# First pass of a four-layer graph network: turned rows are copied out of PSUM by VectorE instead of ScalarE

## The chip, the cores and the metric

The kernel runs on one core of a Trainium2 chip. The metric is the device time of one launch in microseconds, as the median of several runs. TensorE (PE in the profile) multiplies matrices and transposes, and writes its results to PSUM; VectorE (DVE), ScalarE (ACT) and GpSimd (POOL) work element by element; SyncE (SP) and GpSimd issue the transfers. Each engine works off its own list of instructions in order and waits on semaphores for the others.

## What is computed

Rows of 64 numbers for 100000 nodes, and 25000 edges sorted by destination, go through four graph layers, each with a residual and a layer norm behind it. Cut to its core:

```python
x = _layernorm(x + attention_layer(x, edge_attr_16[:20000], src, dst))     # softmax over each node's edges
x = _layernorm(x + sage_layers(x, src, dst))                               # three layers, below
x = _layernorm(x + gru_rounds(x, edge_attr_4, src, dst))                   # two rounds, below
x = _layernorm(x + message_layer(x, edge_attr_32, src, dst))

# sage_layers, for i in 0, 1, 2
agg = segment_sum(x[src], dst) / degree
h = relu(layer_norm(agg @ w_l[i] + b_l[i] + x @ w_r[i], gamma[i], beta[i]))
x = h + (x @ w_res + b_res if i == 0 else x)                               # behind the last: x @ w_fc + b_fc

# gru_rounds, for t in 0, 1
a = segment_sum(concat(hv[src], hv[dst], e) @ W_msg[t] + b_msg[t], dst)
r, z = sigmoid(gates of a and hv)
n = tanh(i_n + r * h_n)
hv = (1 - z) * n + z * hv
```

(The sketch leaves out which layer uses how many of the edges.) Nearly all nodes get no message, since there are 25000 edges for 100000 nodes. For those every layer depends on the node's own row alone.

## The kernel before

The kernel treats two kinds of tiles. A node tile holds 1024 nodes' rows, and its whole way through the four layers is done as if it had no edges (98 tiles, in batches of two). An edge tile holds 1024 edges (25 tiles), worked on in pairs. Nine passes go over the edge tiles: first `src`, then `d0` to `d5`, `d6a` and `d6b`. The pass `src` takes the rows of the edges' source nodes through all layers as if they had no messages, and stores what it has after each of six levels to tables in HBM. The later passes gather from them. The node batches are spread over the passes `src` to `d6a` as filling.

Rows come in with a row for each partition, are turned by TensorE (features on the partitions, 512 columns of two halves), and stay turned. For the tables they have to be turned back. That is `turn_out` (L472): four transposes write the 128x512 tile to the PSUM bank PB of that tile. Then the bank is copied to the buffer `rows_o` in SBUF, and SP stores it (`store_level`, L1432). In the pass `src` this happens at levels 1 to 5 for each tile; level 6 takes another way (`row_scaled`, L1011).

The order of the work is written out by hand in `take_turns`, and is the same on TensorE, ScalarE and VectorE. In `src` one step is a loop iteration over four edge tiles, as two pairs, and two node batches. A pair has ten rounds, a node batch nine. Edge rounds and node rounds alternate, and the edge round comes right behind the node round of the same kind: node's layer 1, edge's layer 1, node's layer 2, and so on. The last round of a pair is merged with the first of the next. Each round is a generator step (`yield`) in the function `chain`, which each engine has once.

The rounds that matter here, as `src` has them:

- A layer round (levels 1, 2, 3). TensorE turns the pair's rows out (L477), makes the centred product in the bank PA (L492), then the variance: a matmul of ScalarE's squares (L483) that writes to PB, the bank of the turned rows. ScalarE squares (L719) and takes the reciprocal root (L721). VectorE scales (L987) and has three or four more operations (L1019, L1024, L1028 or L1030).
- A gate round (levels 4, 5). TensorE turns the rows out (L477), makes the gates r in PA and z in PB (L492) and n in PA (L516). ScalarE has the sigmoids (L726, L728) and the tanh (L730). VectorE has L1038, then, behind the tanh, L1047, L1051, L1055 and in the second round L1060.

On ScalarE, `rows_out` (L745, the copy is L750) stands at the head of these rounds. It waits for the turned rows and for the store of the level before. In the gate rounds TensorE's product of r waits for the copies by name (`rows_out4`, `rows_out5`). In the layer rounds nothing names them on TensorE; there the variance waits for ScalarE's squares, which come behind the copies in ScalarE's list.

PA and PB have two banks for the two tiles of a pair and two for a node batch.

Of the kernel before, what the change touches and what calls it, by code (L numbers as in the profile page):

```python
# [35 lines left out]
B = 4  # L36
M = 2
# [5 lines left out]
def build(nc, a, out):  # L43
# [18 lines left out]
    chain = (["turned_in", "x_in"] + norm(0) + sage(0) + sage(1) + sage(2) + norm(4) + gru(0) + gru(1)  # L62
             + ["summed"] + norm(5))
# [23 lines left out]
    NODES = {ph: f"nodes_{ph}" for ph, (_, batches) in STEP.items() if batches}  # L87
# [8 lines left out]
    is_nodes = lambda ph: ph.startswith("nodes_")  # L96
# [45 lines left out]
    with ExitStack() as ctx:  # L142
# [9 lines left out]
        S = {k: sem(k) for k in count}  # L152
# [52 lines left out]
        PA, PB = banks("PA"), banks("PB")  # L205
# [119 lines left out]
        def each_step(eng, ph, edge_rounds, node_rounds=None, peel=False, fresh=lambda: None):  # L325

            size = STEP[ph][0] * B
            if peel:
                take_turns(ph, 0, edge_rounds, node_rounds, fresh)
            with eng.Fori(size if peel else 0, TE - size, size) as t:  # L330
                take_turns(ph, t, edge_rounds, node_rounds, fresh)
            take_turns(ph, TE - 1, edge_rounds, node_rounds, fresh, last=True)
# [17 lines left out]
        def wait(eng, ph, stage, t, b):  # L350

            k = kind(ph, stage)
            if is_nodes(ph):
                eng.wait_ge(S[k], node_place(ph, t, NODE_INC * M * turns[ph, k])
                            + NODE_INC * (turn[ph, stage] * M + b - B + 1))
            else:
                eng.wait_ge(S[k], t * turns[ph, k] + (base[ph, k] + turns[ph, k] * (b // 2 * 2)
                                                      + turn[ph, stage] * pair_size(t) + b % 2 + 1))
# [29 lines left out]
        def wait_stored(eng, ph, t, b, k):  # L388

            if is_nodes(ph):  # L390
                eng.wait_ge(stored[b], node_place(ph, t, 16) + 1)
            else:
                eng.wait_ge(stored[b], t * (4 * STORES.get(ph, 0)) + (before(STORES, ph, b) + 16 * k + 1))
# [33 lines left out]
        def _(pe):  # L427
# [52 lines left out]
            def variance(ph, t, bs, l):  # L480
                for b in bs:
                    wait(pe, ph, f"squared{l}", t, b)
                    mm(PB[b][:, :], mean_block[:, :], R[b][:, :], start=True, stop=True)\  # L483
                        .then_inc(sem_of(ph, "variance"), per(ph))

# [210 lines left out]
        def _(act):  # L696
# [48 lines left out]
            def rows_out(ph, t, bs, level, k):  # L745

                for b in bs:
                    wait(act, ph, f"turned_out{level}", t, b)
                    wait_stored(act, ph, t, b, k)
                    fn(rows_o[b][:, :], PB[b][:, :], ACT.Copy).then_inc(sem_of(ph, "rows_out"), per(ph))  # L750
# [11 lines left out]
            turn_back(16)  # L762
            act.wait_ge(prep_dve, 4)

            def chain(ph, t, bs, saving):
                def out_of(level):
                    if saving:
                        rows_out(ph, t, bs, level, level - 1)
                bank = PB if is_nodes(ph) else PA
                per_tile(ph, t, bs, "x_in", ["turned_in"], lambda b: fn(X[b][:, :], bank[b][:, :], ACT.Copy))  # L770
                if not is_nodes(ph):
                    yield
                norm_of(ph, t, bs, 0)
                yield
                for i in range(3):
                    out_of(1 + i)
                    norm_of(ph, t, bs, 1 + i)
                    yield
                norm_of(ph, t, bs, 4)
                yield  # L780
                for r in range(2):
                    out_of(4 + r)
                    gates(ph, t, bs, r, False)
                    yield
                if is_nodes(ph):
                    norm_of(ph, t, bs, 5)
                    yield
                    row_norm(ph, t, bs)
                else:
                    row_squares(ph, t, bs, "row_product", PA)  # L790
                    yield
                    row_rstd(ph, t, bs)
                yield

            def nodes_of(ph):
                return lambda t: chain(NODES[ph], t, range(B, B + M), False)

            def fresh():
                tables["loaded"] = None

            each_step(act, "src", lambda t, bs: chain("src", t, bs, True), nodes_of("src"), fresh=fresh)

            def edge_inputs(ph, t, bs, dst):
                per_tile(ph, t, bs, "src_in", ["turned_in"], lambda b: fn(XS[b][:, :], PA[b][:, :], ACT.Copy))
# [102 lines left out]
        def _(dve):  # L907
# [107 lines left out]
            def sage_layer(ph, t, bs, i):  # L1015
                for b in bs:
                    norm_of(ph, t, [b], 1 + i, Z)
                    wait(dve, ph, f"normed{1 + i}", t, b)
                    v.tensor_scalar(Z[b][:, :], Z[b][:, :], bcol[f"g{i}"], bcol[f"be{i}"], ALU.mult, ALU.add)\  # L1019
                        .then_inc(sem_of(ph, "scaled_norm"), per(ph))  # L1020

                    wait(dve, ph, f"scaled_norm{i}", t, b)
                    if i == 0:
                        v.tensor_scalar(Z[b][:, :], Z[b][:, :], 0.0, bcol["bres"], ALU.max, ALU.add)\  # L1024
                            .then_inc(sem_of(ph, "relu"), per(ph))
                        wait(dve, ph, "relu", t, b)
                        wait(dve, ph, "residual_mm", t, b)
                        op = v.tensor_tensor(Y[b][:, :], PB[b][:, :], Z[b][:, :], ALU.add)  # L1028
                    else:
                        op = v.scalar_tensor_tensor(Y[b][:, :], Z[b][:, :], 0.0, Y[b][:, :], ALU.max, ALU.add)  # L1030
                    op.then_inc(sem_of(ph, "added"), per(ph))

            def gates(ph, t, bs, r, msg):
                st = X if r == 0 else Y
                tmp = Y if r == 0 else W
                for b in bs:
                    wait(dve, ph, f"gate_n{r}", t, b)
                    v.scalar_tensor_tensor(R[b][:, :], PA[b][:, :], bcol[f"hh_n{r}"], R[b][:, :], ALU.add, ALU.mult)\  # L1038
                        .then_inc(sem_of(ph, "reset"), per(ph))
                    if msg:  # L1040
                        wait(dve, ph, f"reset{r}", t, b)
                        v.tensor_tensor(R[b][:, :], PB[b][:, :], R[b][:, :], ALU.add)\
                            .then_inc(sem_of(ph, "reset_sum"), per(ph))

                for b in bs:
                    wait(dve, ph, f"tanh{r}", t, b)
                    v.tensor_tensor(tmp[b][:, :], st[b][:, :], R[b][:, :], ALU.subtract)\  # L1047
                        .then_inc(sem_of(ph, "diff"), per(ph))
                for b in bs:
                    wait(dve, ph, f"diff{r}", t, b)  # L1050
                    v.tensor_tensor(tmp[b][:, :], tmp[b][:, :], Z[b][:, :], ALU.mult)\  # L1051
                        .then_inc(sem_of(ph, "scaled"), per(ph))
                for b in bs:
                    wait(dve, ph, f"scaled{r}", t, b)
                    v.tensor_tensor(Y[b][:, :], tmp[b][:, :], R[b][:, :], ALU.add)\  # L1055
                        .then_inc(sem_of(ph, "hidden"), per(ph))
                if r == 1:
                    for b in bs:
                        wait(dve, ph, "hidden1", t, b)
                        v.tensor_tensor(Y[b][:, :], Y[b][:, :], X[b][:, :], ALU.add)\  # L1060
                            .then_inc(sem_of(ph, "summed"), per(ph))

            def chain(ph, t, bs):
                if not is_nodes(ph):
                    yield
                norm_of(ph, t, bs, 0, X)
                yield
                for i in range(3):
                    sage_layer(ph, t, bs, i)
                    yield  # L1070
                norm_of(ph, t, bs, 4, X)
                yield
                for r in range(2):
                    gates(ph, t, bs, r, False)
                    yield
                if is_nodes(ph):
                    norm_of(ph, t, bs, 5, X)
                    yield
                    row_norm(ph, t, bs, 0, lambda b: wait_stored(dve, ph, t, b, 0))
                else:  # L1080
                    row_sums(ph, t, bs)
                    yield
                    row_scaled(ph, t, bs, PA, lambda b: wait_stored(dve, ph, t, b, 5))
                yield

            def nodes_of(ph):
                return lambda t: chain(NODES[ph], t, range(B, B + M))
# [655 lines left out]
```

## Time and profile before

| | |
|---|---|
| median of 3 runs | 5076.3 us (5075.84 to 5077.25) |
| the profiled execution | 5064.72 us, of which the span is 5062.9 us |
| TensorE matmul / weight load | 3992.9 us (79%) / 1896.2 us (37%) |
| VectorE, ScalarE, GpSimd | 3144.8 us (62%), 2668.3 us (53%), 2488.1 us (49%) |
| mean granted clock of TensorE | 0.915 of full speed |
| all copies of turned rows by ScalarE | 275, 151.6 us; 125 of them in the first pass |

The first pass lies between about 94 and 1268 us of the span. In the rows below, times are microseconds from the span's start; an engine name is followed by the line of the kernel, the operation, the tiles written and read (buffer numbers left out), their shapes and the count. A bracket at the end is the time for which the engine had been idle, and what ended that. PEclk is the clock that TensorE was granted, as a share of 2.4 GHz; 0.50 is 1.2 GHz. A matmul in fp32 shows as two instructions.

### The profile page before, as it was taken

The page shows a single profiled execution, that of the slowest core. Times are in us where ns is not written, and L with a number is a line of the kernel's source. Part 1 is how long each engine was busy: PE and PEld are TensorE (multiplying, and loading weights), DVE is VectorE, ACT ScalarE, POOL GpSimd, SP SyncE. Part 2 cuts the span into 40 slices and gives each one's busy share as a digit, 9 for nine tenths or more (in the row PEclk, how much of TensorE's full clock was granted, in tenths as well). Part 3 has the DMA queues.
Part 4 walks back from the last instruction along what each step waited for, and adds up shares of the span by engine and source line. Part 5 has one row for each costly group of instructions (what it writes and reads, how often), then busy time and mean ns, then how long its engine had stood idle before and what let it go on. Part 6 is the DMA issues. An engine that isn't in the chain of part 4 may idle for free.

```text
span 5062.9 us, 54139 instructions
## 1 busy us (share of the span) xinstructions
PE 3992.9 (79%) x11433; PEld 1896.2 (37%) x11433; DVE 3144.8 (62%) x4618; ACT 2668.3 (53%) x3962; POOL 2488.1 (49%) x2768
## 2 busy tenths in 40 slices
PE   4888888898777877776988879978887788788631
PEld 2434434443333333333434434434443334344431
DVE  3766766666777777765767767755565555555431
ACT  2666666666566665663545556644444444455300
POOL 5243243334777666306746746444414343177376
PEclk9999999999999989998999999999999899899865
DMA  4211111111222323218956635433323333144431
GB/s 57 49 58 47 52 56 46 56 46 42 73 73 67 78 53 77 72 33 112 159 100 160 156 103 157 146 82 91 103 80 87 81 104 95 51 108 110 133 103 43
DMA packets 615025, 430.46 MB, mean 85 GB/s; under 512 B 429039, under 2 KB 431769, under 8 KB 614839
## 3 DMA queue, kind: packets, MB, share of 16 engines
q1 hardware_dynamic: 462409, 360.73, 24.0%
q0 software_dynamic: 76800, 64.99, 8.0%
q10 hardware_dynamic: 75650, 3.08, 1.6%
q14 instruction: 129, 1.06, 0.1%
q8 instruction: 37, 0.61, 0.0%
HBM read 252.17 MB, written 180.01 MB: 85 GB/s over the span
## 4 chain that ended last, share of the span: by engine, by line
PE 56%; issue 13%; DVE 11%; POOL 9%; ACT 8%; SPq 1%; DMA 1%; ACTq 0%; POOLq 0%; DVEq 0%
PE PA L492 22%; PE PB L483 13%; PE PB L492 7%; POOL rows L1635 5%; PE PA L516 4%; POOL out L1707 3%; PE PA L462 2%; DVE R L1038 2%; PE PA L469 1%; PE PB L477 1%; ACT R L719 1%; ACT L710 1%; ACT R L721 1%; DVE Z L987 1%; ACT R L730 1%
## 5 line engine op out<-in xcount | busy, mean ns | idle before, releaser
L1635 POOL DMA_INDIRECT rows<-table,gi x1000 | 980.0, 980 | 383.0 <-issue 280.7
L483 PE MATMUL PB<-R,mean_block 128*128 128x512 f32 x1726 | 896.7, 635 | 128.4 <-ACT R L719 112.7
L719 ACT ACTIVATE R<-PA,bcent 128x512 f32<-128x512 f32 x863 | 582.1, 687 | 683.8 <-PE PA L492 668.1
L721 ACT ACTIVATE R<-PB,eps 128x512 f32<-128x512 f32 x863 | 593.2, 687 | 331.5 <-PE PB L483 331.5
L1635 POOL DMA_INDIRECT rows<-in_x,gi x600 | 596.4, 994 | 212.6 <-issue 170.7
L987 DVE SCALAR_TENSOR_TENSOR X<-PA,bcent,R 128x512 f32<-128x512 f32 x419 | 312.4, 750 | 561.4 <-ACT R L721 550.5
L492 PE MATMUL PA<-Y,wcentred 128*128 128x512 f32 x888 | 480.1, 642 | 116.3 <-DVE Y L1030 104.0
L483 PEld LDWEIGHTS PB<-R,mean_block 128*128 128x128 f32 x1726 | 291.3, 196 | 720.5 <-issue 544.6
L1038 DVE SCALAR_TENSOR_TENSOR R<-PA,bias,R 128x512 f32<-128x512 f32 x296 | 220.9, 750 | 498.3 <-PE PA L516 291.2
L987 DVE SCALAR_TENSOR_TENSOR Z<-PA,bcent,R 128x512 f32<-128x512 f32 x444 | 331.1, 746 | 286.4 <-ACT R L721 285.8
L1587 POOL COPY gi<-src_slot 128x8 int32 (+1 forms) x125 | 28.9, 232 | 803.3 <-PE PA L469 342.8
L492 PE MATMUL PA<-X,centre 128*128 128x512 f32 x592 | 326.5, 653 | 96.7 <-ACT X L770 96.7
L730 ACT ACTIVATE R<-R,bias 128x512 f32<-128x512 f32 x296 | 212.9, 722 | 232.1 <-DVE R L1038 127.6
L710 ACT ACT_TABLE_LOAD x246 | 315.6, 1283 | 4.4
L462 PE MATMUL PA<-wcentred,X 128*128 128x128 f32 x984 | 169.2, 315 | 172.0 <-DVE AG L1300 167.7
L492 PE MATMUL PB<-X,wraw 128*128 128x512 f32 x592 | 288.1, 603 | 5.1 <-ACT R L721 1.6
L492 PEld LDWEIGHTS PA<-Y,wcentred 128*128 128x128 f32 x888 | 167.1, 202 | 333.0 <-issue 266.6
L1019 DVE TENSOR_SCALAR Z<-Z,bias 128x512 f32<-128x512 f32 x444 | 253.3, 571 | 37.3
L726 ACT ACTIVATE R<-PA,gate_b 128x512 f32<-128x512 f32 x296 | 198.4, 685 | 147.6 <-PE PA L492 145.6
L492 PE MATMUL PA<-Y,wraw 128*128 128x512 f32 x296 | 183.8, 746 | 108.9 <-DVE Y L1055 89.8
L1707 POOL DMA_INDIRECT out<-rows_o,gv x200 | 207.8, 1039 | 106.3 <-issue 55.0
L728 ACT ACTIVATE Z<-PB,gate_b 128x512 f32<-128x512 f32 x296 | 200.3, 688 | 95.5 <-PE PB L492 95.3
(248 smaller groups left out, 7025.1 us busy)
## 6 DMA issues: line engine op xcount, KB each, us to landing
SAME<-same_d SPq DMA_DIRECT2D x175, 256.5 KB
table<-rows_o SPq DMA_DIRECT2D x150, 256.0 KB
table<-rows_o SPq DMA_DIRECT2D x300, 128.0 KB
X<-state SPq DMA_DIRECT2D x150, 256.0 KB
DEG<-inv_degree_d SPq DMA_DIRECT2D x100, 256.0 KB
rows<-in_x SPq DMA_DIRECT2D x98, 256.0 KB, 4.0
out<-rows_o SPq DMA_DIRECT2D x98, 256.0 KB, 2.8
state<-X SPq DMA_DIRECT2D x75, 256.0 KB
```

Of the source, the lines that this page charges most:

```text
L462: last = mm(PA[b][:, q * P:(q + 1) * P], tokens, w, start=(k == 0), stop=(k == len(pairs) - 1))
L483: mm(PB[b][:, :], mean_block[:, :], R[b][:, :], start=True, stop=True)\
L492: last = mm(bank[b][:, :], w, st[b][:, :], start=(k == 0), stop=(k == len(pairs) - 1))
L710: nc.scalar.preload_act_table_set(which)
L719: lambda b: fn(R[b][:, :], PA[b][:, :], ACT.Square, bias=bcent[:, c:c + 1]))
L721: lambda b: fn(R[b][:, :], PB[b][:, :], ACT.Abs_reciprocal_sqrt, bias=eps[:, :]))
L730: lambda b: fn(R[b][:, :], R[b][:, :], ACT.Tanh, bias=bcol[f"ih_n{r}"]))
L987: v.scalar_tensor_tensor(dst[b][:, :], PA[b][:, :], bcent[:, c:c + 1], R[b][:, :], ALU.add, ALU.mult)\
L1019: v.tensor_scalar(Z[b][:, :], Z[b][:, :], bcol[f"g{i}"], bcol[f"be{i}"], ALU.mult, ALU.add)\
L1038: v.scalar_tensor_tensor(R[b][:, :], PA[b][:, :], bcol[f"hh_n{r}"], R[b][:, :], ALU.add, ALU.mult)\
L1635: g.indirect_dma_start(to[b][:, c * D:c * D + D], None, from_, column_of(gi[b], 8 * k + j))\
L1707: g.indirect_dma_start(out, column_of(gv[b], j), rows_o[b][:, c * D:c * D + D], None, bounds_check=N - 1, oob_is_err=False).then_inc(scatt ...
```

## The change

In the pass `src` alone, the copies move from ScalarE's list to VectorE's, to the head of the same rounds. The variance of the three layer rounds gets a wait for the copy, since the order of ScalarE's list doesn't ensure any more that the bank has been read. The gate product has that wait already. Node batches and the later passes have no change: there ScalarE's `rows_out` stays.

```diff
             def variance(ph, t, bs, l):
                 for b in bs:
                     wait(pe, ph, f"squared{l}", t, b)
+                    if ph == "src" and l in (1, 2, 3):
+                        wait(pe, ph, f"rows_out{l}", t, b)
                     mm(PB[b][:, :], mean_block[:, :], R[b][:, :], start=True, stop=True)\
                         .then_inc(sem_of(ph, "variance"), per(ph))
...
-            def chain(ph, t, bs, saving):
-                def out_of(level):
-                    if saving:
-                        rows_out(ph, t, bs, level, level - 1)
+            def chain(ph, t, bs):
...
                 for i in range(3):
-                    out_of(1 + i)
                     norm_of(ph, t, bs, 1 + i)
                     yield
                 norm_of(ph, t, bs, 4)
                 yield
                 for r in range(2):
-                    out_of(4 + r)
                     gates(ph, t, bs, r, False)
                     yield
...
+            def rows_out(ph, t, bs, level):
+
+                for b in bs if not is_nodes(ph) else ():
+                    wait(dve, ph, f"turned_out{level}", t, b)
+                    wait_stored(dve, ph, t, b, level - 1)
+                    v.tensor_copy(rows_o[b][:, :], PB[b][:, :]).then_inc(S["rows_out"], 1)
+
             def chain(ph, t, bs):
                 if not is_nodes(ph):
                     yield
                 norm_of(ph, t, bs, 0, X)
                 yield
                 for i in range(3):
+                    rows_out(ph, t, bs, 1 + i)
                     sage_layer(ph, t, bs, i)
                     yield
                 norm_of(ph, t, bs, 4, X)
                 yield
                 for r in range(2):
+                    rows_out(ph, t, bs, 4 + r)
                     gates(ph, t, bs, r, False)
                     yield
```

## Rows read from the trace of the kernel before

**Rows 1.** The page: busy time, share of the span and instructions of each engine.
```profile
PE 3992.9 (79%) x11433; PEld 1896.2 (37%) x11433; DVE 3144.8 (62%) x4618; ACT 2668.3 (53%) x3962; POOL 2488.1 (49%) x2768
```

**Rows 2.** Sums by window: one step of the first pass; columns on the first line.
```profile
core 0: us, PE busy (x) PEld busy (x) DVE busy (x) ACT busy (x) POOL busy (x), PEclk, DMA share, GB/s
...
633.00:827.00 194.00, 168.53 (x488) 77.30 (x489) 124.89 (x192) 127.89 (x195) 71.65 (x85) 0.95 0.18 55
```

**Rows 3.** Waits, first pass (94 to 1268 us): us in total, times, longest.
```profile
POOL gi L1587 <- PE PA L469: 499.6, 9, 118.9
...
PE PA L492 <- ACT rows_o L750: 38.0, 26, 1.9
```

**Rows 4.** Groups by line, same stretch: busy us, mean ns, idle before.
```profile
L750 ACT ACTIVATE rows_o<-PB 128x512 f32<-128x512 f32 x125 | 67.4, 589 | 23.0 <-PE PB L477 23.0
```

**Rows 5.** Timeline, level 1 of one pair: start, duration, instruction.
```profile
651.65 1.04 PE L477 MATMUL PB<-ident,X 128*128 128x128 f32 x8
...
652.37 1.08 ACT L750 ACTIVATE rows_o<-PB 128x512 f32<-128x512 f32 x2 [1.79 <-PE PB L477]
...
653.59 0.69 ACT L719 ACTIVATE R<-PA,bcent 128x512 f32<-128x512 f32 x1
...
654.33 1.99 PE L483 MATMUL PB<-R,mean_block 128*128 128x512 f32 x4
...
654.60 0.69 DVE L1028 TENSOR_TENSOR Y<-PB,Z 128x512 f32<-128x512 f32 x1
```

**Rows 6.** Timeline, level 2 of the same pair.
```profile
664.47 1.98 PE L483 MATMUL PB<-R,mean_block 128*128 128x512 f32 x4
...
665.63 0.69 DVE L1030 SCALAR_TENSOR_TENSOR Y<-Z,Y 128x512 f32<-128x512 f32 x1
...
666.36 0.75 DVE L987 SCALAR_TENSOR_TENSOR Z<-PA,bcent,R 128x512 f32<-128x512 f32 x1
```

**Rows 7.** Timeline, level 3 of the same pair.
```profile
672.74 1.99 PE L483 MATMUL PB<-R,mean_block 128*128 128x512 f32 x4
...
674.19 0.69 DVE L1030 SCALAR_TENSOR_TENSOR Y<-Z,Y 128x512 f32<-128x512 f32 x1
...
674.79 0.75 DVE L987 SCALAR_TENSOR_TENSOR Z<-PA,bcent,R 128x512 f32<-128x512 f32 x1
```

**Rows 8.** Timeline, level 4 of the same pair.
```profile
690.51 1.04 PE L477 MATMUL PB<-ident,X 128*128 128x128 f32 x8
...
692.26 1.06 ACT L750 ACTIVATE rows_o<-PB 128x512 f32<-128x512 f32 x2
...
692.98 1.96 PE L492 MATMUL PA<-X,wraw 128*128 128x512 f32 x4 [1.43 <-ACT rows_o L750]
...
694.26 1.29 DVE L1055 TENSOR_TENSOR Y<-Y,R 128x512 f32<-128x512 f32 x2
```

**Rows 9.** Timeline, level 5 of the same pair.
```profile
703.35 1.04 PE L477 MATMUL PB<-ident,Y 128*128 128x128 f32 x8
...
705.82 1.96 PE L492 MATMUL PA<-Y,wraw 128*128 128x512 f32 x4 [1.43 <-ACT rows_o L750]
...
708.31 1.29 DVE L1060 TENSOR_TENSOR Y<-Y,X 128x512 f32<-128x512 f32 x2
```

**Rows 10.** Groups by line, VectorE, before the first pass (0 to 94 us).
```profile
L940 DVE COPY wcentred<-PB 128x512 f32<-128x512 f32 x1 | 0.7, 691 | 4.2 <-PE PB L443 4.2
...
L934 DVE COPY wturned<-PA 128x512 f32<-128x512 f32 x1 | 0.7, 677 | 0.0
```

**Rows 11.** The tile rows_o: stores' ns min/median/max, first and last start; landing.
```profile
L1432 SPq DMA_DIRECT2D table<-rows_o x150: 327/332/371, 95.3 to 1268.8; - x150
...
DMA to landing us min/median/max: 2.0/2.2/9.5
```

**Rows 12.** Timeline of TensorE behind four waits, in this pass and the next.
```profile
636.21 3.75 PE L492 MATMUL PA<-X,centre 128*128 128x512 f32 x4 [6.84 <-ACT X L770]
...
727.08 3.45 PE L492 MATMUL PA<-X,centre 128*128 128x512 f32 x4 [2.46 <-ACT X L770]
...
1410.86 3.75 PE L492 MATMUL PA<-Y,wraw 128*128 128x512 f32 x4 [4.42 <-DVE Y L1055]
...
1517.00 1.96 PE L492 MATMUL PA<-X,centre 128*128 128x512 f32 x4 [2.46 <-ACT X L770]
```

**Rows 13.** Sums by window, behind a wait of 1.43 us and one of 4.42.
```profile
693.00:696.00 3.00, 3.00 (x7) 1.39 (x8) 2.55 (x5) 1.86 (x4) 0.00 (x0) 1.00 0.47 175
...
1410.90:1415.90 5.00, 5.00 (x6) 2.11 (x7) 1.66 (x3) 3.37 (x5) 3.59 (x5) 0.50 0.09 17
```

More of the change, by code:

```diff
@@ L795, in nodes_of @@
             def nodes_of(ph):
-                return lambda t: chain(NODES[ph], t, range(B, B + M), False)
+                return lambda t: chain(NODES[ph], t, range(B, B + M))
             def fresh():
                 tables["loaded"] = None
-            each_step(act, "src", lambda t, bs: chain("src", t, bs, True), nodes_of("src"), fresh=fresh)
+            each_step(act, "src", lambda t, bs: chain("src", t, bs), nodes_of("src"), fresh=fresh)
             def edge_inputs(ph, t, bs, dst):
```

## The prediction

> **What bounds the kernel now.** I read the page first. TensorE is busy for 79% of the span, VectorE for 62%, ScalarE for 53% [rows 1]. That is a mean over nine passes, and the change touches one, so next I took one step of the first pass, four edge tiles and four node tiles, from 633 to 827 us [rows 2]: TensorE is busy 168.53 of 194 us (87%) at a granted clock of 0.95, ScalarE 127.89 (66%), VectorE 124.89 (64%). TensorE sets the pace, and ScalarE and VectorE look equally free. The view of the waits for this pass [rows 3] says what the copies cost today: TensorE waited 38.0 us in 26 waits for a copy by ScalarE. GpSimd waited 499.6 us for TensorE, so gathers are far ahead. The view by line [rows 4] gives the copies: 125 of them (25 tiles, 5 levels), 67.4 us, 589 ns each.
>
> These sums hide the order in time, and the change is about order. The timeline of one edge pair has five places, one for each level, and 13 such groups lie in the pass (12 pairs and the last tile). In all of them the reader is to see one thing: TensorE runs a round ahead of VectorE. It turns the edge pair's rows while VectorE still works on the node pair's round before.
>
> - Level 1 [rows 5]: rows are turned at 651.65. The variance matmul of the edge pair, which overwrites the bank, starts at 654.33. VectorE finishes the node round at 654.60 + 0.69 = 655.29.
> - Level 2 [rows 6]: variance at 664.47; node round over at 665.63 + 0.69 = 666.32; VectorE goes on at once, at 666.36.
> - Level 3 [rows 7]: variance at 672.74; node round over at 674.19 + 0.69 = 674.88.
> - Level 4 [rows 8]: rows turned at 690.51; the gate product waits 1.43 us for ScalarE's copy and starts at 692.98; VectorE's node round is over at 694.26 + 1.29 = 695.55.
> - Level 5 [rows 9]: rows turned at 703.35; gate product at 705.82, after the same wait of 1.43; node round over at 708.31 + 1.29 = 709.60.
>
> **The change, part by part.**
>
> *What ScalarE loses.* 125 copies, 67.4 us [rows 4]. At levels 1 to 3 ScalarE's next work, the squares, hardly waits for them: at level 1 the second copy ends at 652.37 + 1.08 = 653.45 and the first square starts at 653.59 [rows 5]. What follows the squares is the variance, which from now on waits for VectorE anyway. At levels 4 and 5 the gate product waited for the copies, 38.0 us in all; that wait isn't removed but passed to another engine. I take the gain at zero. Its upper bound is the 38.0 us, if VectorE's copies cost nothing.
>
> *What VectorE gets.* 125 copies out of PSUM. The preparation has VectorE copies of that size, 677 and 691 ns [rows 10]; I take 0.68. VectorE has some 69 us free in 194 [rows 2], so 0.68 us a copy, 85 us in all, isn't the trouble. The trouble is the place: its queue runs in order, so the copy of an edge round can't start before the node round ahead of it is over, though its data have lain in PSUM since long.
>
> *The added wait.* The variance matmul (levels 1 to 3) now waits for the copy by name, and the gate product (4 and 5) does as before. VectorE starts an instruction about 0.09 us before the end of the one before it is recorded (674.79 against 674.88 [rows 7]), the copy takes 0.68, and the hand-over to TensorE I put at 0.09, an estimate (from ScalarE's first copy, 692.26 + 0.59 = 692.85, to the gate product at 692.98 it is 0.13 [rows 4, 8]). So TensorE goes on 0.68 us after VectorE's node round is over. The added delays are:
> level 1: 655.29 + 0.68 - 654.33 = 1.64; level 2: 666.32 + 0.68 - 664.47 = 2.53; level 3: 674.88 + 0.68 - 672.74 = 2.82; level 4: 695.55 + 0.68 - 692.98 = 3.25; level 5: 709.60 + 0.68 - 705.82 = 4.46. The sum is 14.70 us for a pair, and 13 x 14.70 = 191 us. The second copy doesn't add to it: it ends 0.6 us after the first, and the first tile's two of the four matmuls (1.99 us in all [rows 5]) take longer.
>
> *Why nothing takes it back.* Behind the waiting matmul, in TensorE's queue, stands the next node round, so both chains stop. ScalarE and VectorE have only those two chains to work on, so after each place all shift alike and the next place finds the same distance between TensorE and VectorE. One check: could VectorE's edge round start later than TensorE's shift explains? At level 2 it started at 666.36 [rows 6], 1.89 us after the variance; in the new order it starts 1.89 us after the delayed variance, a shift of 2.53 again. The stores of the rows, 327 to 371 ns of issue each, start as much later; a store lands in 2.0 to 2.2 us as a rule [rows 11], and the next copy into the same buffer is more than 8 us away, so the wait for it stays free, and SP's queue behind it (node stores and loads) shifts with the rest. GpSimd's 499.6 us of waiting covers the gathers [rows 3].
>
> *TensorE's clock.* TensorE will now stand still for about 1.43 + 3.25 = 4.7 us at level 4 and 5.9 at level 5, and 1.6 to 2.8 us at levels 1 to 3. The rows show what follows such waits. After 4.42 us of waiting four matmuls took 3.75 us instead of 1.88 [rows 12], and in the 5 us from there the granted clock was 0.50, the 1.2 GHz level [rows 13]. The same follows the 6.84 us at 636.21 [rows 12]. After 1.43 us it stayed at 1.00 [rows 8, 13]. After 2.46 us there is one row of each kind: 3.45 us at 727.08 and 1.96 at 1517.00 [rows 12]. So I take half of 5.0 us, less a little that ran beside VectorE, 2.4 us, for each of levels 4 and 5. For levels 2 and 3 the bounds are 0 and 2.5; I take 0.8, a fall at about every third place. Level 1, at 1.6 us, is near the 1.43: nothing. The sum is 2 x 2.4 + 2 x 0.8 = 6.4 us a pair, 83 us in all, between 0 and 13 x 10 = 130.
>
> *Sum.* 191 + 83 = 274 us. The profiled execution took 5064.7 us (span 5062.9 and 1.8 around it); the median of the runs is 5076.3, 11.6 more, and it is that one that I add to: 5350 us, 5.4% slower. The runs differ by 1.4 us, and 0.2% (10 us) is about what a measurement can tell from no change.
>
> **The rivals.**
> - *The clock stays up* and only the waits count: 5076 + 191 = 5267. For it: windows right behind the present waits at the gates read 1.00 [rows 13]. Against it: those waits are a third as long. The Trainium skill (page "TensorE: Matmul & The Clock Gate", section "Loop structure matters more than you think") lists a VectorE copy out of PSUM between two tiles' matmuls among what doesn't cost TensorE its clock. By that rule the time is this rival's; the row after 4.42 us, a wait for VectorE too, disagrees [rows 12].
> - *Part of the shift is absorbed* in the three layer rounds, because VectorE catches up there, and only the gates pay: 13 x (3.25 + 4.46 + 4.8) = 163, so 5239. Against it: at level 2 VectorE has no idle time at all between its rounds.
> - *The clock falls at every place and stays down longer*, also in the pair's thin end: 191 + 130 = 321 and some more, about 5405.
> - *Faster*: VectorE comes to the copy before TensorE needs the bank, and the 26 waits go: 5076 - 38 = 5038. This decides by one sign: the node round's end plus 0.68 must lie before TensorE's start. At all five levels it lies after it, by 1.6 to 4.5 us. For it speaks only VectorE's share of free time, which is elsewhere.
> - *The change does nothing that can be measured*: it would need the waits to fall on time that is idle today. TensorE idles 13% of the step [rows 2], but apart from the waits of 1.43 us that lies where a pair ends, as at 727.08 [rows 12].
>
> **How the numbers follow.** Forecast (waits, and the clock at the gates): 56%. Clock stays up: 20%. Absorbed in part: 8%. Clock worse: 10%. Faster 3%, no change 3%. That gives slower 0.94, same 0.03, faster 0.03. The range takes in the clock's two ends, from a little under 5267 to a little over 5405: 5255 to 5415. That leaves out the absorbed case, faster and no change, 14%, and some of the tails.
>
> **What would show it.** In the waits of the new pass: TensorE's variance waiting for VectorE's copy, 1.6 to 2.8 us a time, and the gate products 4.7 and 5.9 us, 26 of them, near 138 us in sum; a granted clock of about 0.9 or less in steps that had 0.95; steps of about 236 us instead of 194; all other passes unchanged. The prediction is wrong if VectorE's copies start right after the turn, or if the waits stand but later waits shrink by as much.

## The result, and the profile after

The changed kernel takes 5354.6 us (median of 6 runs, 5350.26 to 5360.19); the kernel before took 5074.7 beside it. The ratio is 1.0553, with a 95% interval of 1.0543 to 1.0564: 280 us more. The forecast was 5350, and 274 more. The profiled execution's span is 5351.3 us, 288.4 longer than that of before. VectorE's last operation of the first pass starts at 1548.8 instead of 1268.0, so 281 of it lie in that pass. All the other passes together took 3801 us instead of 3794.

The page, in answer to [rows 1]: VectorE has 125 instructions more, ScalarE 125 fewer, and all shares have fallen, because the span has grown.

```profile
PE 4090.0 (76%) x11433; PEld 1934.6 (36%) x11433; DVE 3218.5 (60%) x4743; ACT 2604.8 (49%) x3837; POOL 2492.1 (47%) x2768
```

The sums by window, in answer to [rows 2]: from one level 1 to that of two pairs later, which is one step. First the kernel before, then the changed one.

```profile
559.20:744.40 185.20, 163.11 (x481) 75.69 (x480) 125.00 (x193) 121.48 (x186) 66.75 (x78) 0.96 0.16 52
```

```profile
668.40:896.30 227.90, 176.36 (x480) 81.86 (x480) 137.28 (x213) 111.42 (x166) 65.08 (x76) 0.90 0.13 42
```

A step has grown from 185.2 to 227.9 us, 42.7 for two pairs, at a clock of 0.90 instead of 0.96. TensorE's busy time rose by 13 us with the same matmuls: that is the clock. VectorE's rose by 12 us, its twenty copies, whose ends overlap a little, and no more.

The waits of TensorE in the first pass (94 to 1600 us), in answer to [rows 3], and the group of VectorE's copies, in answer to [rows 4, 10]:

```profile
PE PA L494 <- DVE rows_o L1065: 140.0, 26, 6.4
PE PB L485 <- DVE rows_o L1065: 92.4, 39, 4.1
```

```profile
L1065 DVE COPY rows_o<-PB 128x512 f32<-128x512 f32 x125 | 80.1, 680 | 0.0
```

The copies take 80.1 us and VectorE was never idle ahead of one: each came straight from the work queued before it. TensorE waited 232.4 us for them. It had waited 38.0 us for ScalarE.

The timeline of TensorE at the five levels of one pair, in answer to [rows 5 to 9]:

```profile
779.35 1.04 PE L477 MATMUL PB<-ident,X 128*128 128x128 f32 x8
...
783.83 1.96 PE L485 MATMUL PB<-R,mean_block 128*128 128x512 f32 x4 [1.72 <-DVE rows_o L1065]
...
796.79 1.96 PE L485 MATMUL PB<-R,mean_block 128*128 128x512 f32 x4 [2.76 <-DVE rows_o L1065]
...
807.67 1.95 PE L485 MATMUL PB<-R,mean_block 128*128 128x512 f32 x4 [2.56 <-DVE rows_o L1065]
...
825.40 1.04 PE L477 MATMUL PB<-ident,X 128*128 128x128 f32 x8
...
831.19 3.75 PE L494 MATMUL PA<-X,wraw 128*128 128x512 f32 x4 [4.75 <-DVE rows_o L1065]
834.73 2.93 PE L494 MATMUL PB<-X,wraw 128*128 128x512 f32 x4
...
851.35 3.75 PE L494 MATMUL PA<-Y,wraw 128*128 128x512 f32 x4 [5.95 <-DVE rows_o L1065]
854.90 3.09 PE L494 MATMUL PB<-Y,wraw 128*128 128x512 f32 x4
```

And VectorE at level 4 of that pair:

```profile
829.16 1.28 DVE L1052 TENSOR_TENSOR Y<-Y,R 128x512 f32<-128x512 f32 x2
830.36 1.28 DVE L1065 COPY rows_o<-PB 128x512 f32<-128x512 f32 x2
```

Read the two together. The rows are turned by 825.40 + 1.04 = 826.44. VectorE begins to copy them at 830.36, as soon as the node round's last operation lets it, and TensorE goes on at 831.19. Then its matmuls run slow: four take 3.75 us and the next four 2.93. In the kernel before the first four took 1.96 [rows 8, 9] and the next four 1.88. That is the fall of the clock which [rows 12, 13] show behind long waits; here is its level behind a gate wait of the changed kernel, at level 5 of the pair before the one above:

```profile
736.00:741.00 5.00, 4.51 (x6) 1.96 (x7) 0.94 (x2) 1.37 (x2) 0.00 (x0) 0.50 0.28 105
```

0.50 is the 1.2 GHz level. The Trainium skill (page "TensorE: Matmul & The Clock Gate", section "HAM oscillation — how this bites in real kernels") describes a kernel whose tiles each wait in front of their matmuls and so each start at the lower clock; at the gate rounds the trace agrees (3.75 us behind 4.75 and 5.95 us of waiting), with VectorE's copy in the place of that kernel's transfer.

### The profile page after: what moved, and what is told of

Read it like the earlier page. It is cut to its first block, busy times and chain, and to the rows that moved or that the text cites. A ratio compares the mean times of both kernels' runs of the same rounds, so it can differ in the third digit from the quotient of the medians.

```text
span 5351.3 us, 54214 instructions
## 1 busy us (share of the span) xinstructions
PE 4090.0 (76%) x11433; PEld 1934.6 (36%) x11433; DVE 3218.5 (60%) x4743; ACT 2604.8 (49%) x3837; POOL 2492.1 (47%) x2768
## 4 chain that ended last, share of the span: by engine, by line
PE 53%; issue 14%; DVE 14%; POOL 8%; ACT 8%; SPq 1%; DMA 1%; DVEq 0%; ACTq 0%; POOLq 0%
PE PA L494 21%; PE PB L485 13%; PE PB L494 7%; POOL rows L1641 5%; PE PA L518 4%; POOL out L1713 3%; PE PA L462 2%; DVE Z L984 2%; DVE R L1035 2%; DVE Z L1016 2%; ACT R L723 1%; PE PA L469 1%; ACT R L721 1%; ACT L712 1%; ACT R L732 1%
## 5 line engine op out<-in xcount | busy, mean ns | idle before, releaser
L485 PE MATMUL PB<-R,mean_block 128*128 128x512 f32 x1726 | 919.4, 649 | 218.6 <-ACT R L721 111.8
L494 PE MATMUL PA<-Y,wcentred 128*128 128x512 f32 x888 | 491.1, 655 | 113.8 <-DVE Y L1027 102.4
L494 PE MATMUL PA<-Y,wraw 128*128 128x512 f32 x296 | 204.0, 819 | 166.2 <-DVE Y L1052 88.4
```

The lines of the kernel that those rows point to most:

```text
L494: last = mm(bank[b][:, :], w, st[b][:, :], start=(k == 0), stop=(k == len(pairs) - 1))
```

## The experiments

The theory on trial: the cost lies in the place of the copies in VectorE's list, as waits of TensorE, and then in the clock behind those waits. The main rival: the engine itself is the cost, each copy by VectorE being dear wherever it stands.

**Half of the levels, twice.** The diff shows the condition under which VectorE copies; at the other levels ScalarE copies as in the kernel before (not shown here).

```diff
+DVE_LEVELS = (4, 5)          # the other run: (1, 2, 3)
...
-                for b in bs if not is_nodes(ph) else ():
+                for b in bs if not is_nodes(ph) and level in DVE_LEVELS else ():
```

> VectorE copies at levels 4 and 5 alone (50 of the 125 copies); ScalarE keeps levels 1 to 3. Theory of the prediction, place in VectorE's queue and then TensorE's clock: the two gate waits cost 3.25 + 4.46 us and the clock behind them 2 x 2.4 us, 13 times, 163 us: about 5238 us. Rival, the engine (a copy by VectorE costs what it costs wherever it stands, 280 us for 125 copies): 50/125 of 280, 112 us: about 5187.

Measured: 5250.0 us, ratio 1.0337 (1.0319 to 1.0355) to 5076.4: 173.6 us more.

> VectorE copies at levels 1 to 3 alone (75 of the 125 copies); ScalarE keeps the gate rounds. Theory of place and clock: 13 x (1.64 + 2.53 + 2.82 + 1.6 of clock), 112 us: about 5187 us. Rival, the engine: 75/125 of 280, 168 us: about 5243. With the run of the gate rounds alone the two theories exchange their numbers.

Measured: 5191.3 us, ratio 1.0222 (1.0205 to 1.0239): 114.9 us more. The theory is off by 12 and 4 us, the rival by 63 and 52. Here are the waits of the two runs, gates first, then layers:

```profile
PE PA L495 <- DVE rows_o L1071: 140.2, 26, 6.6
```

```profile
PE PB L486 <- DVE rows_o L1071: 92.8, 39, 4.1
PE PA L495 <- ACT rows_o L753: 38.0, 26, 1.9
```

50 copies in the gate rounds cost more than 75 in the layer rounds. A price for each copy can't give that; the distances from TensorE to the end of VectorE's node round do. The clock parts separately. In the gate rounds 173.6 - (140.2 - 38.0) = 71 us remain when the waits are taken off, 2.7 for each of 26 places. In the layer rounds 114.9 - 92.8 = 22 us remain, 0.85 for each of 26 places, if levels 2 and 3 bear it all. That these remainders are the clock is to be seen in TensorE's busy time in the first pass, which has the same matmuls in all three kernels (before, gates alone, layers alone):

```profile
94.00:1269.00 1175.00, 1028.55 (x3008) 479.32 (x3005) 795.39 (x1219) 761.91 (x1167) 429.48 (x492) 0.96 0.18 51
```

```profile
94.00:1436.00 1342.00, 1095.38 (x2999) 502.34 (x2997) 823.47 (x1266) 736.47 (x1115) 435.63 (x500) 0.90 0.16 45
```

```profile
94.00:1379.00 1285.00, 1049.58 (x2998) 488.81 (x2997) 837.84 (x1290) 722.98 (x1092) 435.30 (x505) 0.95 0.16 47
```

It is 67 us longer with the gates alone and 21 with the layers alone, at a granted clock of 0.90 and 0.95 instead of 0.96.

**The wait filled with work.** Products whose results are overwritten keep TensorE going while VectorE comes to the copy.

```diff
+            def filler(bs, r, st, n):
+                for k in range(n):
+                    b = bs[k % len(bs)]
+                    mm(PA[b][:, :], wat[f"hh_r{r}"], st[b][:, :], start=True, stop=True)
...
                 out_of(4, X, "normed4")
+                if saving:
+                    filler(bs, 0, X, 5)
...
```

> The changed kernel; TensorE makes 5 (level 4) and 6 (level 5) products behind the turned rows, whose results the gate product overwrites, so that it works through most of its wait for VectorE's copy. They are added work that the result doesn't need. Theory that the clock's fall behind these waits is a cost of its own, 2 x 2.4 us a pair: granted clock in the first pass back to near 0.95, about 62 us faster than the changed kernel, 5292 us. Rival, the waits alone cost all of the 280 us and the clock nothing: no change, 5354, or slower where a product delays the gate product.

Measured: 5292.7 us, ratio to the kernel before 1.0423 (1.0405 to 1.0440); the changed kernel has 1.0553. So 62 us went by the medians (66 by the ratios), though TensorE does more. The first pass by window, changed kernel and this one:

```profile
94.00:1550.00 1456.00, 1118.95 (x3002) 513.91 (x3001) 869.05 (x1342) 698.73 (x1042) 445.56 (x514) 0.90 0.14 41
```

```profile
94.00:1486.00 1392.00, 1179.20 (x3286) 540.53 (x3285) 869.29 (x1342) 698.79 (x1042) 443.60 (x512) 0.95 0.15 43
```

The clock is back at 0.95, and the gate product again takes its normal time:

```profile
692.58 1.96 PE L494 MATMUL PA<-X,wraw 128*128 128x512 f32 x4 [0.45 <-DVE rows_o L1074]
...
709.95 1.95 PE L494 MATMUL PA<-Y,wraw 128*128 128x512 f32 x4 [0.80 <-DVE rows_o L1074]
```

VectorE's work is as in the changed kernel, and the gate product comes no earlier behind the copy, since it still waits for it. So the 62 us are the clock's own part at the gates. What this run still takes beyond the kernel before, 216 us, is the 194 us by which the waits for copies had grown in the changed kernel, and the 22 us of clock in the layer rounds.

**The same copies, half a round earlier.** All 125 copies stay on VectorE, and all waits on TensorE. Each pair of copies stands in the midst of the node round ahead.

```diff
+            due = []
+
+            def copies():
+                while due:
+                    rows_out(*due.pop())
...
                     op.then_inc(sem_of(ph, "added"), per(ph))
+                    if is_nodes(ph) and b == bs[0]:
+                        copies()
...
                             .then_inc(sem_of(ph, "reset_sum"), per(ph))
+                if is_nodes(ph):
+                    copies()
```

An edge round leaves its next copy in `due`; the node round that comes between takes it.

> The changed kernel with the same 125 copies on VectorE and the same waits on TensorE, but each pair of copies stands inside the node round ahead (behind the first node tile's operations in a layer round, behind L1038 in a gate round) instead of behind it. Theory of place: the waits nearly go, at levels 2 and 3 about 0.4 to 1.6 us stay since VectorE is full there, at levels 4 and 5 the gate product starts 0.7 us earlier than with ScalarE; about 5085 us, between 5060 and 5115. Rival, the engine: 5354 as in the changed kernel, or at least 125 x 0.68 = 85 us above the kernel before.

Measured: 5081.1 us, ratio 1.0010 (1.0001 to 1.0020): 275 of the 280 us are gone, and the first pass has a clock of 0.96 as before the change. The waits that are left, and VectorE at level 4:

```profile
PE PA L494 <- DVE rows_o L1017: 19.8, 26, 1.2
...
PE PB L485 <- DVE rows_o L1017: 13.3, 26, 1.7
```

```profile
694.82 1.61 DVE L1050 SCALAR_TENSOR_TENSOR R<-PA,bias,R 128x512 f32<-128x512 f32 x2 [2.89 <-PE PA L518]
696.34 1.28 DVE L1017 COPY rows_o<-PB 128x512 f32<-128x512 f32 x2
697.54 1.28 DVE L1061 TENSOR_TENSOR Y<-X,R 128x512 f32<-128x512 f32 x2
```

This run decides between the theory and the rival. Engine, number and duration of the copies (125, 680 ns each) are those of the changed kernel; only the place differs.

**The named wait alone.** The kernel before with the two added lines of `variance`, and no other part.

> The kernel before with one part of the change alone: TensorE's variance waits by name for the copy at levels 1 to 3, while ScalarE still makes all copies. Theory of place: the named wait is over when the squares are (ScalarE's list is in order), so the wait itself costs nothing: 5076 us as the kernel before, within 10. Rival: 75 added waits of TensorE cost something by themselves, 0.1 us or more each: 5084 or more.

Measured: 5068.4 us, ratio 0.9997 (0.9987 to 1.0007). The wait as such costs nothing that shows (7 us less to 4 us more by the interval, where the rival has 8 or more). It costs when what it names is late.

**The wait at the product that needs it.** The gate product of r writes PA; the turned rows lie in PB, which only the product of z overwrites. So the wait can stand one product later. First with ScalarE's copies, from the kernel before:

```diff
-                product(ph, t, bs, PB, [(wat[f"hh_z{r}"], st)] + m("z"), f"gate_z{r}", [])
+                product(ph, t, bs, PB, [(wat[f"hh_z{r}"], st)] + m("z"), f"gate_z{r}", bank_read)
...
-                gates(ph, t, bs, 0, X, ["normed4"] + ["rows_out4"] * saving, False)
+                gates(ph, t, bs, 0, X, ["normed4"], False, ["rows_out4"] * saving)
...
```

Level 5 has the same edit, and `gates` a new argument `bank_read`.

> The kernel before (ScalarE copies), but in the gate rounds the wait for the copy stands ahead of the product of gate z, which overwrites the bank PB, and no longer ahead of that of gate r, which writes PA. Theory: the 26 waits of 1.43 us fall under gate r's products (1.7 us a pair), 38.0 us less: about 5038 us. Rival: ScalarE's sigmoid of r, which comes behind the copies in its list, becomes the late one and gives some of it back: 5050 to 5076.

Measured: 5044.6 us against 5081.3 before, ratio 0.9943 (0.9920 to 0.9965). Once more, in another set of runs:

> ScalarE copies and the wait ahead of gate z once more, beside the run with VectorE's copies in the gate rounds, on one chip: 37 us under the kernel before, about 5040 us.

Measured: 5034.6 us against 5069.6, ratio 0.9928 (0.9914 to 0.9943). By the medians 37 and 35 us went, by the ratios 29 (18 to 41) and 36 (29 to 44): most of the 38.0 us of [rows 3]. What is left of the wait for the copies, and one gate round:

```profile
PE PB L492 <- ACT rows_o L750: 1.8, 2, 0.9
```

```profile
674.39 1.04 PE L477 MATMUL PB<-ident,X 128*128 128x128 f32 x8
675.26 1.88 PE L492 MATMUL PA<-X,wraw 128*128 128x512 f32 x4
676.98 1.88 PE L492 MATMUL PB<-X,wraw 128*128 128x512 f32 x4
```

The same edit in the changed kernel:

> The changed kernel (VectorE copies) with the wait for the copy ahead of gate z instead of gate r. Theory of place: the waits of 4.7 and 5.9 us shrink by the 1.72 us of gate r's products, 26 x 1.72 = 45 us, and the clock falls at level 4 a little less often, 0 to 15 us: between 5295 and 5310. Rival: ScalarE and VectorE take over as the late ones, less than half of that: over 5330.

Measured: 5304.2 us, ratio to the kernel before 1.0452 (1.0427 to 1.0478). That is 50 us less than the changed kernel. The gate waits fell from 140.0 to 94.7 us, by 45, as worked out:

```profile
PE PB L494 <- DVE rows_o L1065: 94.7, 26, 5.4
PE PB L485 <- DVE rows_o L1065: 93.3, 39, 3.8
```

And with VectorE's copies half a round earlier:

> VectorE copies inside the node round ahead, as in the run of that name, and the wait ahead of gate z. Theory: at levels 4 and 5 the copy is over before gate z needs the bank, so some 0.7 us more a gate round is won, 26 x 0.7 = 19 us: about 5062 us; the layer rounds keep their loss of some 20 us, since VectorE is full there, so it stays behind the same wait with ScalarE's copies. Rival, that ScalarE without copies is worth more than VectorE's loss: under 5038.

Measured: 5073.9 us, ratio 0.9991 (0.9978 to 1.0003). The expected figure was 12 us too low, and the time can't be told from that of the kernel before. TensorE hardly waits for copies in the gate rounds any more (0.4 us in all), but once in each group for the node round's last sum, which the copies have pushed back:

```profile
PE PA L494 <- DVE Y L1074: 8.8, 13, 2.4
```

The last run keeps ScalarE for the layer rounds, so that only the gate rounds differ from the second run with the late wait (apart from the named wait in the layer rounds, which cost nothing).

> ScalarE copies at levels 1 to 3; VectorE copies at levels 4 and 5, inside the node round ahead; the wait stands ahead of gate z. Theory: with the wait ahead of gate z, TensorE doesn't wait for the copies with either engine, so who copies in the gate rounds decides nothing on TensorE, and the time is that of ScalarE's copies with the late wait, 5040 us, or some 9 us above it where VectorE's copies delay the node round's last operations. Rival, ScalarE is better off without the 50 copies in front of its sigmoids: under 5030.

Measured: 5050.6 us, ratio 0.9962 (0.9949 to 0.9976), against 5034.6 with ScalarE's copies. VectorE's copies are 16 us worse here, somewhat more than the 9 expected. In the profiled executions, which are 12 us apart, the first pass is 8.3 us longer, about as much as TensorE waits for the node round's last sum (8.9 us). What is left stands outside this pass, where the two kernels are alike, and its cause is open. In neither of the last two runs did the time come down to where the rival, a ScalarE better off without the copies, would have it. The kernel before with the late wait is the fastest of all these kernels, by 0.6 to 0.7% ahead of the kernel before.

## Why the prediction came out

*What bounds the kernel.* The reading that TensorE runs a round ahead of VectorE holds, at all five levels and in all 13 groups: 39 variance waits and 26 gate waits. One number beside it was wrong. The window of 194 us taken for a step held more than one: a step is 185.2 us, and so "steps of about 236" is off too. It is 227.9. The growth, 42.7, is near the 42.2 that the sum gave, since the sum was made for pairs.

*ScalarE's gain, taken at zero.* The runs agree with it, though none measures it alone: with the copies half a round earlier ScalarE has none of them, TensorE still waits 33.1 us for copies (38.0 before), and the time is 5081. No run with VectorE's copies reached the upper bound of 38.0 us; the late wait collected most of it without another engine.

*The added wait.* Forecast 191 us beyond the old waits, measured 140.0 + 92.4 - 38.0 = 194.4. The parts are less exact than the sum. In the twelve pairs the five waits are 1.64, 2.58, 2.56, 4.75 and 5.95 us on average. The forecast was 1.64, 2.53 and 2.82, and at the gates, with the old 1.43, 4.68 and 5.89. Level 3 was put too high, since its row came from one pair, levels 2, 4 and 5 were put a little low, and this evened out to 14.6 us a pair against 14.70. The last tile, taken for a group like the others, added more: 18.9 us. The hand-over, put at 0.09, is 0.15 in the pair shown (the first copy ends at 830.36 + 0.68 = 831.04, TensorE starts at 831.19). The Trainium skill (page "PSUM — Partial Sum Buffer", section "Engine vs sequencer instructions") calls the lists of ScalarE and VectorE strictly first in, first out; the trace agrees, with the copy that stood still for 3.9 us (826.44 to 830.36) behind another chain's work.

*Nothing takes it back.* It holds. The waits for VectorE's copies in the two runs with a part of the levels add up to 233.0 us, against 232.4 in one kernel, and the added times to 288 against 280, with some 9 us of uncertainty in either part. Nothing to speak of was absorbed, and the rival that the layer rounds swallow their shift (5239) is refuted by the run with those levels alone.

*The clock.* Forecast 83 us, and 280 - 194 = 86 remain for it. The gate term was right in size: behind all 26 gate waits the clock fell, and in the twelve pairs the eight matmuls of r and z took 5.0 to 6.5 us, from the first start to that of the next product, where they took 3.51 before. That is 2.3 us more on average; the forecast was 2.4. It was tested by itself in the run with the filled wait: 62 us, where 2 x 2.4 x 13 is 62.4.

The clock's term for the layer rounds came out right by luck. The 0.8 was taken between 0 and 2.5 from two rows that disagreed, as a fall at every third place. In the twelve pairs the clock fell at 11 of the 24 places of levels 2 and 3, nearly every second, and a fall cost only 1.4 to 1.7 us: 0.75 a place. The same wait had either outcome. At level 3 of the pair before the one shown four matmuls took 2.56 us behind 2.56 us of waiting (and the next ones were slow too), where the pair shown has 1.95:

```profile
692.27 2.56 PE L485 MATMUL PB<-R,mean_block 128*128 128x512 f32 x4 [2.56 <-DVE rows_o L1065]
```

What decides between the two isn't shown. At level 1 it fell in none of the pairs (waits of 1.62 to 1.72 us), as forecast; in the last tile, with waits of 3.1 to 4.1 us, it fell at all three levels. The rival by which the clock stays up (5267) fell by the row that the prediction held against it, the one behind 4.42 us of waiting [rows 12]. VectorE's copies out of PSUM cost no clock where TensorE hardly waits for them: all 125, half a round earlier, left it at 0.96.

## What to carry to other kernels

Before work goes to a less busy engine, look in the timeline at what stands ahead of it in that engine's list at the moment the data are ready: here a share of 36% free time was worth nothing, because it lay elsewhere, and a place half a round earlier was worth 275 us. Price such a move as the distance from the consumer's start to the end of the work queued ahead, for each place, and add what TensorE's clock loses behind waits that become long. And put a wait on the instruction that overwrites the buffer, not on the first of its round.

## What the hardware showed that was not expected

Only sizes. Waits of one length don't cost one price. Behind the 24 gate waits of the twelve pairs TensorE lost between 1.5 and 3.0 us of work: at 17 of them not only the first four matmuls were slow (3.4 to 3.75 us) but also the next four (up to 3.1). At levels 2 and 3 waits of 2.5 to 2.8 us cost 1.4 to 1.7 us or nothing. And VectorE's copy of 128x512 out of PSUM takes 680 ns where ScalarE's takes 589 [rows 4]. That is a small part of the result: 0.09 us at each of the 65 waits, some 6 us of the 280 (an estimate from these two means).
